# First attention: stacking on GpSimd and three banks for the maximum's scores; third layer: the maximum's masks as matrix products

### What does this kernel compute?

```python
# first layer: sliding window, key k allowed for query q if 0 <= q - k < 128
scores = jnp.einsum('bhqd,bhkd->bhqk', q, k) * scale + _sliding_mask(S)
attn = jax.nn.softmax(scores, axis=-1)
y = jnp.einsum('bhqk,bhkd->bhqd', attn, v)
...
# third layer: chunks of 64, biases, a scale of its own
q = (x @ Wq.T + bq).reshape(B, T, H, D)
k = (x @ Wk.T + bk).reshape(B, T, H, D)
scores = jnp.einsum('bqhd,bkhd->bhqk', q, k) * attn_scale[0]
scores = jnp.where(mask[None, None], -jnp.inf, scores)
attn = jax.nn.softmax(scores, axis=-1)
out = jnp.einsum('bhqk,bkhd->bhqd', attn, v).reshape(B, T, C)
return out @ Wo.T + bo
```

### What does the change do?

In the first attention (`windowed`) the splits go from the vector engine to GpSimd, as one subtraction of two tiles. For that the scalar engine's rounded copy is scaled by a column that is 0 or 1 by row (`low_rows`), so that no multiplication is left in the split. The eight PSUM banks are dealt anew there: three instead of two for the maximum's scores (SM) and two instead of three for the exponentials' (SE). In the third layer TensorE adds the masks to the maximum's scores, by products of a mask tile with the identity (four per head, 512 in all), and the vector engine takes the maximum with a plain tensor_reduce in place of the tensor_tensor_reduce with a mask operand, without the semaphore increment that stood before it. The third layer keeps two and three banks and its splits on the vector engine.

```diff
@@ -610,12 +610,16 @@
     SLOTS = len(exp_slots)
     N = SLOTS * GH
     NP = 8
-    NSE = 3
-    MASKED = 2 if windowed else 4
+    NSM, NSE = (3, 2) if windowed else (2, 3)
+    MASKED = 2
 
 
     NV = N // GH
     AT_PV = 1
+
+    def slots_ago(s, banks):
+
+        return banks if s >= banks or N % banks == 0 else s + N - max(t for t in range(N) if t % banks == s)
 
     AT_START, AT_K, AT_Q, AT_O, AT_V, AT_END = 0, 0, 2, 3, 5, N - 1
 
@@ -661,6 +665,7 @@
         w = Weights(nc, ctx, net, name, WIDTH)
         masks = sb("masks", [P, MASKS, P], BF16)
         q_bias = sb("q_bias", [P, GROUPS])
+        low_rows = [sb(f"low_rows{k}", [P, 1 + GROUPS]) for k in range(2)]
         v_t = sb("v_t", [P, CH])
         vals = sb("vals", [P, NB, HEADS, QUAD])
         v_last = sb("v_last", [P, NB, GH, DH])
@@ -670,7 +675,7 @@
         qm_st = [sb(f"qm_st{i}", [P, CH], F32R) for i in range(2)]
         k_st = [sb(f"k_st{i}", [P, CH], F32R) for i in range(2)]
         k_head = [sb(f"k_head{g}", [P, GH, CH], F32R) for g in range(GROUPS)]
-        max_mask = sb("max_mask", [P, MASKED, P])
+        max_mask = sb("max_mask", [P, MASKED, P]) if windowed else None
         mx = sb("mx", [P, HEADS, NB])
         m_rest = sb("m_rest", [P, NB, GH])
         m_stage = sb("m_stage", [P, NB, P], BF16)
@@ -680,7 +685,7 @@
         attn = sb("attn", [P, CH])
         a_hi = sb("a_hi", [P, CH], F32R)
         a_lo = sb("a_lo", [P, CH], F32R)
-        SM = [ps(f"SM{i}", [P, CH]) for i in range(2)]
+        SM = [ps(f"SM{i}", [P, CH]) for i in range(NSM)]
         SE = [ps(f"SE{i}", [P, CH]) for i in range(NSE)]
         OT = ps("OT", [P, CH])
         BANK = {b: ps(f"bank_{b}", [P, CH]) for b in "AB"}
@@ -776,9 +781,26 @@
                             keep_allowed(c, g, s)
                             if g == 2 and s == AT_START + 2 and lag is not None:
                                 norm.pool_root(pool, lag)
+                            if s == AT_K + 1 and (g < 2 or more):
+                                split(f"K{(g + 2) % GROUPS}", c, (c, g))
+                            if s == AT_Q + 1 and (g < 2 or more):
+                                split(f"Q{(g + 2) % GROUPS}", c)
+
+                def split(e, c, placed=None):
+
+                    g, k = int(e[1]), int(e[0] == "K")
+                    pool.wait_ge(free["A"], nth("A", e, c) + 1)
+                    if placed is not None:
+                        pool.wait_ge(k_placed[placed[1]], 16 * GH * (placed[0] + 1))
+                    dst = (k_st if k else q_st)[g % 2]
+                    pool.tensor_tensor(dst[:], raw[k][:], raw_hi[k][:].bitcast(F32), ALU.subtract).then_inc(split_ready, 1)
+
+                def split_before():
+                    for e in ("K0", "Q0", "K1", "Q1"):
+                        split(e, -1)
 
                 if gate is None:
-                    chunks(pool, lambda: None, windowed_body, lambda: norm.pool_root(pool, NC - 1), first=FIRST)
+                    chunks(pool, split_before, windowed_body, lambda: norm.pool_root(pool, NC - 1), first=FIRST)
                 else:
                     gate.pool_begin(pool)
                     norm.pool_root(pool, 0)
@@ -811,27 +833,28 @@
                     if s == 0:
                         pe.wait_ge(split_ready, 2 * i + 2)
                         pe.wait_ge(k_placed[g], 16 * GH * (c + 1))
-                    if not start(i) or s >= 2:
-                        pe.wait_ge(smax_read, i * N + s - 1)
+                    if not start(i) or s >= NSM:
+                        pe.wait_ge(smax_read, i * N + s - slots_ago(s, NSM) + 1)
 
                 def exp_wait(c, g, s):
 
                     i = c * GROUPS + g
-                    ago = NSE if s >= NSE or N % NSE == 0 else s + N - max(t for t in range(N) if t % NSE == s)
                     if s == 0:
                         if g == 0:
                             pe.wait_ge(free["B"], nth("B", "T0", c - 1) + 1)
                         else:
                             pe.wait_ge(free["B"], nth("B", f"T{g}", c) + 1)
                     if not start(i) or s >= NSE:
-                        pe.wait_ge(exp_done, i * N + s - ago + 1)
+                        pe.wait_ge(exp_done, i * N + s - slots_ago(s, NSE) + 1)
 
                 def max_scores(g, s):
                     r, slot = s // SLOTS, max_slots[s % SLOTS]
                     for k, (a, b0, nb, col, u0, nu, mk) in enumerate(slot):
-                        mm = pe.matmul(SM[s % 2][:, col:col + nb * P], q_st[g % 2][:, a * P:(a + 1) * P],
-                                       k_head[g][:, r, b0 * P:(b0 + nb) * P], start=k == 0, stop=k == len(slot) - 1)
-                    mm.then_inc(smax_full, 1)
+                        mm = pe.matmul(SM[s % NSM][:, col:col + nb * P], q_st[g % 2][:, a * P:(a + 1) * P],
+                                       k_head[g][:, r, b0 * P:(b0 + nb) * P], start=k == 0,
+                                       stop=windowed and k == len(slot) - 1)
+                    if windowed:
+                        mm.then_inc(smax_full, 1)
 
                 def exp_scores(g, s):
                     r, slot = s % GH, exp_slots[s // GH]
@@ -842,6 +865,14 @@
                     if windowed:
                         mm.then_inc(sexp_full, 1)
 
+                def max_masks(s):
+                    last = max_slots[s % SLOTS][-1]
+                    for slot in max_slots[s % SLOTS]:
+                        for k, (table, mcol) in enumerate(slot[6]):
+                            mm = pe.matmul(SM[s % NSM][:, mcol:mcol + P], net.ident16[:], masks[:, table, :],
+                                           start=False, stop=slot is last and k == len(slot[6]) - 1)
+                    mm.then_inc(smax_full, 1)
+
                 def exp_masks(s):
                     last = exp_slots[s // GH][-1]
                     for slot in exp_slots[s // GH]:
@@ -853,6 +884,8 @@
                 def max_slot(c, g, s):
                     max_wait(c, g, s)
                     max_scores(g, s)
+                    if not windowed:
+                        max_masks(s)
 
                 def slots(c, g, s, c1, g1, ahead_slots):
 
@@ -1027,6 +1060,8 @@
                     bias = w.raw[:, BIAS + 4 + g:BIAS + 5 + g] if k else q_bias[:, g:g + 1]
                     scale = 1.0 if k else w.raw[:, BIAS + 10:BIAS + 11]
                     act.activation(raw[k][:], A[:], ACT.Identity, bias=bias, scale=scale)
+                    if windowed:
+                        bias, scale = low_rows[k][:, 1 + g:2 + g], low_rows[k][:, 0:1]
                     act.activation(raw_hi[k][:], A[:], ACT.Identity, bias=bias, scale=scale).then_inc(free["A"], 1)
 
                 def exps(c, g, s):
@@ -1100,7 +1135,7 @@
                 w.act_split(act)
                 if gate is not None:
                     gate.act_begin(act)
-                act.wait_ge(bias_ready, 1)
+                act.wait_ge(bias_ready, 2)
                 act.activation(net.spare[:, 0:1], w.raw[:, 0:1], ACT.Exp)
                 chunks(act, before, body, after, first=FIRST)
 
@@ -1140,12 +1175,16 @@
                     dve.wait_ge(smax_full, i * N + s + 1)
                     if s == 0:
                         wait(dve, m_staged, i)
-                    if not isinstance(i, int):
+                    if windowed and not isinstance(i, int):
                         settle(dve, net)
                     for a, b0, nb, col, u0, nu, mk in slot:
                         used = col + (u0 - b0) * P
-                        first = MASKED - nu if windowed else 0
-                        last = dve.tensor_tensor_reduce(SM[s % 2][:, used:used + nu * P], SM[s % 2][:, used:used + nu * P],
+                        first = MASKED - nu
+                        if not windowed:
+                            last = dve.tensor_reduce(mx[:, GH * g + r, a:a + 1], SM[s % NSM][:, used:used + nu * P],
+                                                     AX.X, ALU.max)
+                            continue
+                        last = dve.tensor_tensor_reduce(SM[s % NSM][:, used:used + nu * P], SM[s % NSM][:, used:used + nu * P],
                                                         max_mask[:, first:first + nu, :].rearrange("p n k -> p (n k)"),
                                                         1.0, NEG * 2, ALU.add, ALU.max,
                                                         mx[:, GH * g + r, a:a + 1])
@@ -1197,14 +1236,16 @@
                     dve.tensor_tensor(a_lo[:], B[:], a_hi[:].bitcast(F32), ALU.subtract).then_inc(free["B"], 1)
 
                 def before():
-                    split("K0", -1)
-                    split("Q0", -1)
+                    if not windowed:
+                        split("K0", -1)
+                        split("Q0", -1)
                     for s in range(N):
                         maximum(0, 0, s)
-                        if s == 2:
+                        if s == 2 and not windowed:
```

(18 more changed lines are left out.)

### What does the profiler show before the change?

One profiled execution on the slowest core, in us unless ns is written; L12 is line 12 of the kernel. 1 busy time (PEld: TensorE's weight loads), 2 busy tenths in 40 slices (PEclk: granted clock), 3 DMA queues, 4 the chain that ended last, 5 costly groups with the idle time before them and its releaser, 6 DMA issues. The chain is left out here.

```text
span 2382.9 us, 38803 instructions
## 1 busy us (share of the span) xinstructions
PE 1838.4 (77%) x10676; PEld 1344.7 (56%) x10676; DVE 1639.2 (69%) x5275; ACT 1248.8 (52%) x2205; POOL 861.6 (36%) x1215
## 2 busy tenths in 40 slices
PE   5888888488466999969988898929954877659990
PEld 4666666355344777745555555518843766547770
DVE  5888888479775565467877787727755766546774
ACT  3665665266233445446655556508855222148883
POOL 3544445289214444310011111124651033331663
PEclk7999999699667999979999999959985999869995
DMA  4111110042004455510011111026632000033653
GB/s 140 28 27 26 26 26 23 14 188 110 36 27 108 146 186 169 169 27 19 23 28 32 28 30 32 23 89 197 239 112 81 5 27 27 26 108 108 215 190 109
DMA packets 94117, 192.08 MB, mean 81 GB/s; under 512 B 15372, under 2 KB 54223, under 8 KB 86816
## 3 DMA queue, kind: packets, MB, share of 16 engines
q1 hardware_dynamic: 75712, 142.38, 18.8%
q0 software_dynamic: 18272, 48.21, 6.2%
HBM read 105.04 MB, written 57.72 MB: 68 GB/s over the span
## 5 line engine op out<-in xcount | busy, mean ns | idle before, releaser
L1039 ACT ACTIVATE L_attn_probs<-L_attn_SE 128x384 f32<-128x384 f32 (+1 forms) x640 | 332.8, 537 | 332.4 <-PE L_attn_SE L849 190.7
L1148 DVE CUSTOM_DVE_ANT_0 L_attn_SM<-L_attn_SM,L_attn_max_mask 128x256 f32<-128x256 f32 (+3 forms) x1024 | 428.9, 465 | 86.3 <-PE L_attn_SM L832 70.8
L832 PE MATMUL L_attn_SM<-L_attn_k_head,L_attn_q_st 128*128 128x256 f32 (+2 forms) x1024 | 281.7, 351 | 76.0 <-DVE L_attn_mx L1148 64.7
L348 POOL TENSOR_TENSOR rstd<-ve,m_half 128x4 f32<-128x4 f32 x48 | 51.8, 1080 | 689.4 <-DVE ve L342 689.2
L839 PE MATMUL L_attn_SE<-L_attn_qm_st,L_attn_k_head 128*128 128x256 f32 (+2 forms) x1024 | 260.1, 323 | 15.9 <-DVE L_attn_qm_st L1170 14.1
L832 PEld LDWEIGHTS L_attn_SM<-L_attn_k_head,L_attn_q_st 128*128 128x128 f32 x1024 | 170.7, 195 | 170.9 <-DVE L_attn_mx L1148 137.6
L2706 POOL DMA_INDIRECT token_y<-L_ffn_ytok,L_ffn_home x184 | 195.1, 1060 | 192.6 <-DVE L_ffn_ytok L2917 145.5
L839 PEld LDWEIGHTS L_attn_SE<-L_attn_qm_st,L_attn_k_head 128*128 128x128 f32 x1024 | 168.3, 193 | 68.0 <-ACT L_attn_probs L1039 34.1
L2965 DVE TENSOR_TENSOR L_ffn_h_lo<-L_ffn_h,L_ffn_h_hi 128x512 fp32r<-128x512 f32 x216 | 150.5, 697 | 75.0 <-ACT L_ffn_h_hi L2801 71.0
L2800 ACT ACTIVATE L_ffn_h<-L_ffn_H,L_ffn_ew 128x512 f32<-128x512 f32 x216 | 149.7, 693 | 85.7 <-PE L_ffn_H L485 78.6
L769 POOL TENSOR_SCALAR_AFFINE_SELECT L_attn_probs<-L_attn_probs 128x256 f32<-128x256 f32 x256 | 105.9, 414 | 200.7 <-ACT L_attn_probs L1039 198.5
(11 more groups left out here) (430 smaller groups left out, 4716.9 us busy)
## 6 DMA issues: line engine op xcount, KB each, us to landing
L_ffn_ew<-split_w SPq DMA_DIRECT2D x47, 1026.5 KB, 5.3
split_w<-es_both POOLq DMA_DIRECT2D x34, 512.0 KB, 4.8
slot_x<-es_zero SPq DMA_DIRECT2D x8, 2080.0 KB, 10.2
L_attn_k_head<-L_attn_k_st SPq DMA_DIRECT2D x256, 64.0 KB, 2.0
L_ffn_wt<-L_ffn_weight_rows SPq DMA_DIRECT2D x8, 2048.0 KB, 7.1
x_tok<-x_new SPq DMA_DIRECT2D x48, 256.0 KB, 2.3
L_ffn_xs<-slot_x SPq DMA_DIRECT2D x46, 260.0 KB
es_raw<-in_L_ffn_w POOLq DMA_DIRECT2D x34, 256.0 KB, 4.5
```

Of the source, the lines that this page charges most:

```text
L832: mm = pe.matmul(SM[s % 2][:, col:col + nb * P], q_st[g % 2][:, a * P:(a + 1) * P], k_head[g][:, r, b0 * P:(b0 + nb) * P], start=k == 0, s ...
L1039: act.activation(probs[(g * N + s) % NP][:, lo:hi], SE[s % NSE][:, lo:hi], ACT.Exp).then_inc(exp_done, 1)
L1148: last = dve.tensor_tensor_reduce(SM[s % 2][:, used:used + nu * P], SM[s % 2][:, used:used + nu * P], max_mask[:, first:first + nu, :].rea ...
```

### What were the times without the change?

| | |
|---|---|
| time, median of 3 runs | 2383.54 us (2379.26 to 2388.31) |
| profiled execution, its own time | 2384.65 us |
| its span in the profile | 2382.9 us |
| busy over the span: TensorE / vector / scalar / GpSimd | 77% / 69% / 52% / 36% |
| 200 to 300 us (first attention): TensorE / vector / scalar / GpSimd busy | 84.57 / 85.17 / 62.03 / 48.77 us |
| 1200 to 1300 us (third layer: the same engines) | 85.75 / 77.58 / 57.78 / 19.43 us |
| 1100 to 1200 us (the same attention): the same | 90.99 / 80.71 / 62.64 / 1.75 us |
| granted TensorE clock, 200 to 300 us and 1200 to 1300 us | 0.97 and 0.98 of full speed |

### Faster or slower?

Faster: a run takes 0.93% less time than it did.

The changed kernel takes 2361.61 us (median of 5 runs, 2357.32 to 2364.25), the kernel before 2383.54 us beside it (5 runs, 2377.77 to 2388.31). The ratio is 0.9907, with a 95% interval of 0.9884 to 0.9930: faster by 22 us. The forecast was 2357 us.

What follows compares the result with a forecast made beforehand. The vector engine (about 85% busy) was taken to pace the first attention, TensorE (about 90%) to be busiest in the third layer. 2383.5 - 26 + 0 gave about 2357 us, range 2328 to 2392 us.

Steps and rivals of the forecast that it cites:

- The first attention, forecast 26 us shorter: First attention: moving the splits off the pacing vector engine gains 20 us of 300 us, or 26 us over 392 us.
- somewhat under half: First attention: share expected back of the 47 us per 300 us leaving the vector engine, taken as 20 us.
- a similar row: First attention: a 128x512 sum taking 1.66 us on GpSimd; two per group add 3.3 us to a 12 us group.
- The third bank: First attention: a third score bank takes away part of the 55.2 us of 300 us that TensorE's weight loads idle.
- the two exponential banks would stall: First attention: exponentials, left with two banks, stall on the scalar engine's long staging; no separate size given.
- The third layer, forecast at 0, give or take 15: Third layer: added mask products on TensorE and the vector engine's saved accumulator reads put equal, 0 us, give or take 15.
- The 512 mask products: Third layer: 512 more products on TensorE, each with a weight load of 0.08 us, some 40 us of issue.
- The lighter maximum: Third layer: vector engine loses 512 accumulator reads of 0.141 us, 72 us less overlap, put equal to the products' cost.
- The way to the other side: Third layer products cost 61 us, shorter maxima return 20, first attention gains only 15: about 2410 us; chance of slower 0.17.

### Why was the prediction right, and where it was off?

The main cause of the measured 22 us is the work that left the vector engine. With the splits of the first attention moved to GpSimd and nothing else changed, the kernel took 2369.5 us beside 2387.0 us, ratio 0.9933, 16 us less; with the third layer's part alone, 2379.5 us beside the same, ratio 0.9967, 8 us less. The two ratios multiply to 0.9900, beside 0.9907 for the whole change. The new dealing of the banks adds nothing to that: the whole change without it took 2357.5 us (ratio 0.9892).

**The first attention, forecast 26 us shorter.** The forecast took the vector engine as the engine that sets the pace (85% busy), counted 47 us of splits and waits for them per 300 us, and took a little under half of that as gain. Once it runs, from its first to its last score, the first attention is 18.2 us shorter in the trace of the changed kernel (394.2 to 376.0 us), and 21.7 us with the splits alone. The mechanism was right, and "somewhat under half" was high: 18.2 us is about 30% of the 62 us that 47 us per 300 us make over 394 us. GpSimd carried the two splits per group as forecast; they took 1.28 us each and not the 1.66 us of a similar row, and its busy share went from 49 to about 70%. The Trainium skill, "GPSIMD Engine Reference", section 3.1 Elementwise, gives about 2.6 cycles per element for a two-input operation; at the 1.2 GHz of that page 512 elements are an estimate of 1.11 us, to which it adds a dispatch. The measured 1.28 us is 15% above that estimate.

**The start, which the forecast left out.** This is the term that was missing. GpSimd's program before its first split consists of memsets and then of the loads of the other layers' weights, seven of them, 4.47 MB in the trace. With the first splits on GpSimd, the placement of the first keys (the copies that lay them out by head) starts at 32.9 us, behind these loads, in place of 25.8 us. TensorE idled 11.8 us for it, and the first score began at 42.0 us in place of 31.6 us. With the loads issued behind the first two splits that wait was 0.70 us and the first score came at 34.4 us. So 10.4 us of the 18.2 us were given back between the two traces before the attention had begun. How much it is in the median is less sure: four executions with the splits on the vector engine began at 28.6, 31.5, 31.6 and 41.4 us, the three with them on GpSimd behind the loads at 41.1, 42.0 and 42.1 us.

**The third bank, said to take away part of TensorE's wait for the maximum, 55.2 us in 300 us.** It did, in the rows (19.3 us after), and it was worth no time. With the banks alone that wait also fell, to 20.8 us, but the wait for the maxima that the vector engine hands over at a group's end rose from 16.7 to 35.0 us in the one trace (the slowest of ten executions), and the kernel was 12 us slower (2400.5 us, ratio 1.005). Beside the moved splits the banks did not pay either: without them the first attention took 369.0 and 372.5 us in two traces, with them 376.0 and 376.7 us. Why the banks alone cost time stays open; the lost bank of the exponentials, a lower granted clock (0.91 to 0.92 in that trace) and a late start were not separated. This step of the forecast failed: a wait on the pacing engine was counted as time to be had from a deeper queue. That the two exponential banks would stall was right in kind: TensorE's loads for the exponentials waited 11.8 us for the scalar engine after the change, 6.2 before.

**The third layer, forecast at 0, give or take 15.** It gave 8 us by the times and 10.0 us in the traces. Both prices were off. The 512 mask products were put at 40 us of issue; with only the products added the kernel took 17 us more (ratio 1.007), about 33 ns each; part of the rest went into gaps of TensorE, whose wait for the maximum fell from 54.9 to 41.8 us of 400. The lighter maximum was put at the same 40 us and gives back about 25 us. It drops an accumulator read of 141 ns per maximum and takes less time itself (684 in place of 695 ns at 512 columns, 279 in place of 331 ns at 128); which of its parts gave the time was not separated. So the mechanism of offsetting terms was right, each term was about half of its size, and their difference was a gain. TensorE's granted clock there went from 1.00, 0.98, 0.94 and 0.99 in four stretches of 100 us to 1.00 in all; what that is worth by itself was not separated either.

**The sum, which came out by luck in part.** By the times of the kernels with one part each, the first attention gave 16 us where 26 us were forecast, and the third layer 8 us where 0 were forecast: 24 us, beside the 22 us measured and the 26 us forecast. Three misses thus nearly cancel: the gain of the splits was put too high, the start's loss was left out, and the third layer's gain was left out. In the traces the parts are +10.4, -18.2 and -10.0 us, together -17.8 us of the -24.6 us between the two spans; 5.2 us of the rest lies in the fourth layer, which the change does not touch. The way to the other side, products that cost 61 us, needed a TensorE without room; the products cost 17 us.

### What carries over to other kernels?

Take work off the engine that sets the pace, and look at what the receiving engine does ahead of its first piece: its one-time work, here loads of weights that are needed much later, is now on the path of the start. A wait on the pacing engine may only move when the queue in front of it gets deeper, as it did here; give that queue a bank only after a run without it. To price an operation that goes into another engine's gaps, run the kernel with it alone added: issue time overstated it more than twofold here.

### What did the hardware show unexpectedly?

- The start is a race even without the splits on GpSimd. A vector operation on 128x4 elements lasted 1.53 us in the changed kernel and with the mask products alone, 3.27 us in the kernel before and 6.76 us with the banks alone and with the loads behind the splits, each time while GpSimd cleared the key tiles. With the banks alone the vector engine's first split began at 28.83 us and the placement at 29.66 us, behind the big load. Its four copies took 9.2 us each in the median to land, and the first score came at 41.4 us; with the mask products alone it came at 28.6 us.

The kernel with the banks alone, timeline from 20 us:

```profile
20.21 7.05 POOL L756 MEMSET L_attn_k_head<- 128x2048 f32 x4
20.53 6.76 DVE L1277 TENSOR_SCALAR L_attn_q_bias<-L_attn_raw 128x4 f32<-128x4 f32 x1
20.66 6.76 DVE L1281 CAST L_attn_max_mask<-L_attn_masks 128x256 f32<-128x256 bf16 x1
```

  Both vector operations end within 0.2 us of the memsets, at about 27.3 us. The Trainium skill, "SBUF — State Buffer", section "SBUF: two separate sides", describes a port pair that VectorE, in its two-port modes, and GpSimd share as an exclusive lock, held for a whole instruction. The trace agrees with a vector engine that is held off. But the four memsets take 1.8 us each, and 6.76 us is nearly the whole chain; why the vector engine did not get in between two of them is open, and that the lock is the reason was not tested.
- Copies of 64 KB that place the keys took 2.0 us to land in the median from 200 to 300 us of the changed kernel. The first four of them took 6.6 us between 32 and 42 us, with 3.47 MB of weights moving beside them:

```profile
q0 software_dynamic: 415, 3.47, 89.5%
q1 hardware_dynamic: 192, 0.26, 8.4%
issues: line engine op xcount, KB each, median us to landing
L_attn_k_head<-L_attn_k_st SPq DMA_DIRECT2D x4, 64.0 KB, 6.6
```

- The fourth layer, untouched, took 539.6 us in the changed kernel's trace, 544.8 us in the one before and 548.6 us in that with the late loads. Differences of this size between two single traces say nothing of a change elsewhere, and they hid most of what the late loads gained in the profiled execution (span 2357.9 us beside 2358.3 us).
